# Square roots of the normalisations moved from ScalarE to VectorE in a decoder layer

**Profiler page.** How to read it: one execution, slowest core, us unless ns; L and a number is a source line. 1 busy time by engine, 2 the same in 40 slices (tenths; PEclk the granted TensorE clock), 3 DMA queues, 4 the chain that set the end, 5 groups by cost and what they waited for, 6 DMA issues and landing times.

```text
span 996.3 us, 16470 instructions
## 1 busy us (share of the span) xinstructions
PE 923.7 (93%) x4996; PEld 737.0 (74%) x4996; DVE 690.2 (69%) x1023; ACT 616.2 (62%) x1156; POOL 344.7 (35%) x423
## 2 busy tenths in 40 slices
PE   3499895899999999999999999888899999999997
PEld 3378784787878877788787777686677777777775
DVE  6457676788888888888888887457655555555554
ACT  2476673899889899898988998644222222222222
POOL 4244341242424323333333222362334344333340
PEclk9699997999999999999999999899999999999999
DMA  4000000000000000000000000200111111111111
GB/s 149 0 2 1 0 0 0 16 18 0 16 1 0 16 0 16 0 16 0 0 0 0 0 0 1 66 4 29 48 33 46 47 47 47 45 34 47 47 32 43
DMA packets 10778, 21.62 MB, mean 22 GB/s; under 512 B 2465, under 2 KB 5153, under 8 KB 10530
## 3 DMA queue, kind: packets, MB, share of 16 engines
q1 hardware_dynamic: 10754, 21.32, 7.1%
HBM read 20.27 MB, written 1.05 MB: 21 GB/s over the span
## 4 chain that ended last, share of the span: by engine, by line
PE 64%; DVE 15%; issue 11%; ACT 8%; POOL 1%; DVEq 0%; ACTq 0%; POOLq 0%
PE banks L1742 8%; PE banks L1740 8%; PE banks L1741 8%; PE banks L1504 6%; DVE nmax L1144 4%; PE banks L1515 3%; DVE pT_l L1150 3%; PE banks L1700 3%; PE banks L1516 3%; PE banks L1701 3%; PE banks L1702 3%; PE banks L1397 3%; PE banks L1494 3%; PE banks L1495 3%; DVE k_st L1139 2%
## 5 line engine op out<-in xcount | busy, mean ns | idle before, releaser
L1150 DVE TENSOR_TENSOR pT_l<-banks,pT_h 128x512 fp32r<-128x512 f32 x256 | 168.1, 686 | 60.1 <-ACT pT_h L764 55.8
L1144 DVE TENSOR_REDUCE nmax<-banks 128x1 f32<-128x1024 f32 x128 | 156.7, 1224 | 9.4 <-PE banks L1495 3.4
L1504 PEld LDWEIGHTS banks<-ident,probs 128*128 128x128 f32 x1024 | 121.3, 140 | 46.4 <-DVE pT_l L1150 22.1
L1504 PE MATMUL banks<-ident,probs 128*128 128x128 f32 x1024 | 149.9, 274 | 5.1 <-DVE pT_l L1150 2.6
L764 ACT ACTIVATE pT_h<-banks 128x512 fp32r<-128x512 f32 x256 | 144.6, 596 | 9.3 <-PE banks L1504 4.9
L758 ACT ACTIVATE probs<-banks,nmax 128x1024 f32<-128x1024 f32 x128 | 142.7, 1114 | 6.3 <-DVE nmax L1144 5.2
L1515 PE MATMUL banks<-pT_h,v_hl 128*128 128x512 f32 x256 | 120.5, 471 | 3.5 <-DVE pT_l L1150 3.3
L1740 PE MATMUL banks<-nT_h,wf_h 128*128 128x512 f32 x272 | 118.8, 437 | 1.6 <-DVE hid L1272 1.6
L887 ACT ACTIVATE hid_h<-hid 128x512 fp32r<-128x512 f32 x68 | 43.0, 632 | 123.6 <-DVE hid L1275 111.9
L534 POOL TENSOR_TENSOR o_all<-o_all,o_low 64x512 f32 (+1 forms) x32 | 41.2, 1288 | 205.8 <-ACT o_low L771 205.8
L1742 PE MATMUL banks<-nT_h,wf_l 128*128 128x512 f32 x272 | 107.5, 395 | 0.0
(11 more groups left out here) (238 smaller groups left out, 1972.5 us busy)
## 6 DMA issues: line engine op xcount, KB each, us to landing
wf_raw<-wf_dram SPq DMA_DIRECT2D x34, 384.0 KB, 3.0
wraw<-wx_dram SPq DMA_DIRECT2D x8, 384.0 KB, 3.1
x_sb<-x_dram SPq DMA_DIRECT2D x2, 512.0 KB, 4.1
ctxT<-ctxT_dram SPq DMA_DIRECT2D x1, 1024.0 KB, 6.9
out_dram<-y_out SPq DMA_DIRECT2D x4, 256.0 KB, 2.5
sel<-sel_dram SPq DMA_DIRECT2D x1, 768.0 KB, 6.2
wqkv<-wqkv_dram SPq DMA_DIRECT2D x1, 384.0 KB, 5.7
wp<-wp_dram SPq DMA_DIRECT2D x1, 256.0 KB, 6.0
```

Of the source, the lines that this page charges most:

```text
L1144: dve.tensor_reduce(nmax[:, h * QB + q:h * QB + q + 1], banks[:, S_BANK + 2 * (q % 2):S_BANK + 2 * (q % 2) + 2] .rearrange("p a n -> p (a ...
L1150: dve.tensor_tensor(pT_l[:, kb % 4], banks[:, PT_BANK + kb % 2], pT_h[:, kb % 4].bitcast(F32), ALU.subtract).then_inc(pTl_ok, 1)
L1504: mm = pe.transpose(banks[:, PT_BANK + kb % 2, q * P:(q + 1) * P], probs[:, h, q, kb * P:(kb + 1) * P], ident[:])
```

**Starting point.**

| what | us |
|---|---|
| busy PE / DVE / ACT / POOL, of the span | 93% / 69% / 62% / 35% |
| first layernorm: end of `ve` to first `xn` | 8.60 to 11.95 |
| head norms: end of the last sum to first use of the root's inverse | 34.88 to 39.02 |
| second layernorm: end of `ve` to first `xn` | 157.76 to 159.32 |
| third, batch 0: end of `ve` to first `xn`, with two scalings of 128x512 between | 660.72 to 666.09 |
| third, batch 1: end of `ve` to first `xn` | 678.90 to 680.19 |
| table loads of ScalarE for Sqrt or back to Exp, 1.28 us each, start | 0.75, 35.26, 153.41, 158.02, 634.07 |

**Reference program.**

```
x = x + attention(layernorm(x))            # x is 2 x 512 x 256, fp32
x = x + cross_attention(layernorm(x), ctx) # 16 heads, 1024 keys
x = x + moe(layernorm(x))                  # 2 shared + 32 routed experts, top 6

layernorm(x) = (x - mean) / sqrt(var + 1e-5)
# in attention, for each token and each of the 16 + 4 heads of 16 values:
q = q / (norm(q) + 1e-6);  k = k / (norm(k) + 1e-6)
softmax over a causal window of 128 keys
```

**Change tried.** A first guess of 1/sqrt(v) comes from two integer operations on the bits, and three Newton steps of three operations each follow, all on VectorE. In the layernorms the result is `rstd` itself. In the head norms it is multiplied by the sum of squares to give the root, and epsilon and the reciprocal follow. ScalarE's roots, the waits for them and the activations that brought the tables go; one Exp at the start of the kernel stays. In the third layernorm the root of a batch is now computed with its statistics (`measure3`), ahead of two scalings for batch 0, and no longer with its normalisation (`norm3`).

```diff
-            act.wait_ge(var_ok, 1)
-            act.activation(sd[:], ve[:], ACT.Sqrt).then_inc(sqrt_ok, 1)
+            act.wait_ge(ident_ok, 2)
+            act.activation(primer[:], ident[:, 0:1], ACT.Exp)
...
-            act.wait_ge(ss_ok, NT + TILES)
-            act.activation(s0[:], ss[:], ACT.Sqrt).then_inc(s0_ok, 1)
-
-            act.activation(primer[:], sd[:], ACT.Exp)
...
-            act.wait_ge(var2_ok, 1)
-            act.activation(sd[:], ve[:], ACT.Sqrt).then_inc(sqrt2_ok, 1)
-            act.activation(rsum[:, 0, 0, 0:1], ve[:, 0:1], ACT.Exp)
...
-            act.activation(sd[:, 0:1], ve[:, 0:1], ACT.Sqrt)
...
-                if v == 3:
-                    root3(0)
...
-            root3(1)
...
-            dve.tensor_scalar(ve[:], mv[:, :, 1], EPS_LN, None, ALU.add).then_inc(var_ok, 1)
-            dve.wait_ge(sqrt_ok, 1)
-
-            step(dve.reciprocal(sr[:], sd[:]))
-            step(dve.tensor_tensor(sr[:], sr[:], ve[:], ALU.mult))
-            step(dve.tensor_tensor(sd[:], sd[:], sr[:], ALU.add))
-            step(dve.tensor_scalar(sd[:], sd[:], 0.5, None, ALU.mult))
-            step(dve.reciprocal(rstd[:], sd[:]))
+
+            def root_of(y_, r_, v_, base):
+
+                step(dve.tensor_scalar(y_.bitcast(I32), v_.bitcast(I32), 1, None, ALU.logical_shift_right), base)
+                step(dve.tensor_scalar(y_.bitcast(I32), y_.bitcast(I32), -1.0, SEED, ALU.mult, ALU.add), base)
+                for _ in range(3):
+                    step(dve.scalar_tensor_tensor(r_, y_, -0.5, v_, ALU.mult, ALU.mult), base)
+                    step(dve.tensor_tensor(r_, r_, y_, ALU.mult), base)
+                    step(dve.scalar_tensor_tensor(y_, r_, 1.5, y_, ALU.add, ALU.mult), base)
+
+            def invert_root(part, base=0):
+
+                v_, r_, y_ = ve[:, part], sr[:, part], rstd[:, part]
+                step(dve.tensor_scalar(v_, mv[:, part, 1], EPS_LN, None, ALU.add), base)
+                root_of(y_, r_, v_, base)
+
+            invert_root(slice(0, NT))
...
-            dve.wait_ge(s0_ok, 1)
-
-            step(dve.tensor_scalar(s1[:], s0[:], 1e-30, None, ALU.max))
-            step(dve.reciprocal(s1[:], s1[:]))
-            step(dve.tensor_tensor(s1[:], s1[:], ss[:], ALU.mult))
-            step(dve.tensor_tensor(s1[:], s1[:], s0[:], ALU.add))
-            step(dve.tensor_scalar(s1[:], s1[:], 0.5, EPS_NORM, ALU.mult, ALU.add))
+            root_of(s0[:], s1[:], ss[:], 0)
+            step(dve.tensor_tensor(s1[:], s0[:], ss[:], ALU.mult))
+            step(dve.tensor_scalar(s1[:], s1[:], EPS_NORM, None, ALU.add))
             step(dve.reciprocal(s0[:], s1[:]))
...
-                part = slice(b * TILES, (b + 1) * TILES)
-                dve.tensor_scalar(ve[:, part], mv[:, part, 1], EPS_LN, None, ALU.add).then_inc(var3_ok, 1)
+                invert_root(slice(b * TILES, (b + 1) * TILES))
 
             def norm3(b):
-                part = slice(b * TILES, (b + 1) * TILES)
-                dve.wait_ge(sqrt3_ok, b + 1)
-                invert(part, 0)
```

More of the change, by code:

```diff
@@ L13 @@
 BF16 = mybir.dt.bfloat16
+I32 = mybir.dt.int32
+SEED = float(0x5f3759df)
 P = 128
@@ L71, in mk_decoder @@
         ve = sb("ve", [P, NT], F32)
-        sd = sb("sd", [P, NT], F32)
         sr = sb("sr", [P, NT], F32)
@@ L75, in mk_decoder @@
         xn = sb("xn", [P, 2, C], F32)
-        primer = sb("primer", [P, NT], F32)
+        primer = sb("primer", [P, 1], F32)
         nT_h = sb("nT_h", [P, KC, B * T], F32R)
@@ L248, in mk_decoder @@
         bias_ok = sem("bias_ok")
-        var2_ok = sem("var2_ok")
-        sqrt2_ok = sem("sqrt2_ok")
         xn2_ok = sem("xn2_ok")
@@ L255, in mk_decoder @@
         x2_ok = sem("x2_ok")
-        var3_ok = sem("var3_ok")
-        sqrt3_ok = sem("sqrt3_ok")
         xn3_ok = sem("xn3_ok")
@@ L304, in mk_decoder @@
         yn_ok = sem("yn_ok")
-        var_ok = sem("var_ok")
-        sqrt_ok = sem("sqrt_ok")
         rope_b = sem("rope_b")
@@ L315, in mk_decoder @@
         ss_ok = sem("ss_ok")
-        s0_ok = sem("s0_ok")
         qn_ok = sem("qn_ok")
@@ L840, in _ @@
                     spread_sums((i + 1) % 2 * 8 + i + 2 * j, j)
[L842 to L845, removed]
             def high_n(b, k):
@@ L1076, in _ @@
                 measure(TILES - 1)
[L1079 to L1101, removed]
             def norm_x2(tt):
@@ L1166, in half @@
                     max_x(head + 2, h, 0)
-            spread([(stats_ok, NT)], var2_ok, sqrt2_ok, 0, measured=True)
+            dve.wait_ge(stats_ok, NT)
+            for t in range(NT):
+                last = dve.bn_aggr(mv[:, t, :], stats[:, t, :])
+            step(last)
+            invert_root(slice(0, NT))
             dve.wait_ge(hl_ok, 2 * (NT + 2))
```

**Effect.** Run time went up by 0.96%.

The changed kernel took 1006.09 us, the median of four runs (1004.23 to 1006.79), against 996.27 us before (994.47 to 997.95): a ratio of 1.0096, 95% interval 1.0073 to 1.0118. On a second chip it took 1004.89 us against 997.73, ratio 1.0066 (1.0042 to 1.0090). It is slower by 7 to 10 us, about twice what was forecast. The profiled execution took 1006.79 us, span 1005.0 us.

What follows compares the result with a forecast made beforehand. TensorE, 93% busy, was taken to wait for VectorE at the five changed places, so longer roots are paid in full. Terms of 1.0, 0.8, 0.5, 1.5 and 0.4 sum to plus 4.2 us: 1000.8 us, range 997.2 to 1004.5.

Steps and rivals of the forecast that it cites:

- the main mechanism: At five places TensorE waits for VectorE, so what a root takes there is paid in full; eleven operations, 2.3 us.
- the head norms: Head norms' root: 4.14 us now, 5.7 us with eleven operations of 160 columns, product, sum and reciprocal; plus 1.5 us.
- batch 1 of the third layernorm: Third layernorm, batch 1: the stretch from the variances to the first tile is 1.29 us now; plus 1.0 us.
- the removed table loads: ScalarE's table loads lie beside other work or where nobody waits for ScalarE; their removal is given nothing.
- One reading behind it: At the table loads at 35.26 and 158.02 us, VectorE and TensorE were said to go on beside them.
- The first layernorm: First layernorm: 3.35 us now with a 1.20 us stall beside GpSimd; such stalls hit some new operations too; plus 0.5 us.
- the second: Second layernorm: the stretch from the variances to the first tile is 1.56 us now; plus 0.8 us.
- batch 0 of the third: Third layernorm, batch 0: loses a 0.7 us ScalarE wait, perhaps stalls, but delays two scalings by 2.3 us; plus 0.4 us.
- the forecast's case for no slowdown: GpSimd stalls vanish: first layernorm minus 1.0 us, third's batch 0 stretch falls by 1.7; leaves plus 0.6, 997.2 us.

**Why the prediction was wrong in size.**

The forecast was 4.2 us slower, at 1000.8 us with a range up to 1004.5; measured was 1006.09 against 996.27. The direction and the main mechanism were right (each operation of a root on VectorE is paid in full), the sum too small, at two steps: three terms were priced too low beside GpSimd, and TensorE's clock had no term.

**The main cause** is the length of the root on VectorE. Each layernorm root went from one ScalarE operation and five on VectorE to eleven dependent ones on VectorE, that of the head norms from one and six to fourteen, at five places that TensorE's work hangs on, and these places grew by 6.3 us in the trace, of the 8.7 us that it grew in all. With two of the three Newton steps taken out, and nothing else, the kernel ran in 997.12 us against 998.47 for the kernel before. The kernel before with four or five meaningless VectorE operations added behind each root lost as much as the change did within the noise (ratio 1.0076, 1.0045 to 1.0108, against 1.0066, 1.0042 to 1.0090, on the same chip).

**Right:** the head norms (forecast 1.5 us, measured 1.52) and batch 1 of the third layernorm (1.0 and 0.92), where GpSimd is idle and a sum of operation times is all there is. Right also that the removed table loads give nothing: with copies in place of the square roots in the kernel before, four loads were gone and the time was 997.98 us against 998.47 (ratio 0.9970 to 1.0008), with the head norms' stretch at 4.14 us in both. One reading behind it was off: at 35.26 us only VectorE goes on beside the load, while TensorE is idle for 11.26 us, until 44.56. It changed nothing, since VectorE needed nothing that stood behind the load.

**Mis-sized: the terms beside GpSimd.** The first layernorm was put at 0.5 us and measured 1.50 (2.17 in a second profile), the second at 0.8 and measured 1.4, batch 0 of the third at 0.4 and measured 0.98 (1.68). The forecast said that a stall beside GpSimd, as it had seen one of 1.20 us, will hit some of the eleven operations too, but for the first layernorm it added half a microsecond only, for the second none.

- First layernorm: the chain from the end of the variances' operation to the first normalisation grew by 0.71 us, near the forecast, with two Newton operations at 0.52 and 1.12 us in place of 0.17, where the kernel before had two stalled ones of 1.20 and 0.77. But the variances' operation ahead of it took 1.94 us in place of 0.17, and 0.98 us came back because the first normalisation no longer stalled. Part of this is chance and not the change: the stall depends on when GpSimd starts, and the kernel before with copies in place of its roots, whose chain is as long as before, started the transposes 0.86 us later.
- Second layernorm: the integer operation that multiplies took 0.62 us and a Newton operation 0.40, in place of 0.17.
- Batch 0 of the third: the root itself ran clean, and its stretch fell by 1.96 us, from 5.37 to 3.41, by more than the 1.7 that the forecast's case for no slowdown supposed. But the four normalisations behind it took 4.26 us in place of 1.38: the stall moved to the operations that now stood beside GpSimd's, and the reordering only shifted it.

**Missing: the clock.** The sum had no term for what a longer wait does to TensorE. Ahead of the last transposes its idle time went from 0.82 to 1.74 us, and the granted clock over the router's eight products fell from 1.00 to a mean of 0.53, from 0.40 to 0.63 us a product: 1.44 us. With eight extra products in that gap and the root unchanged, the clock stayed at 1.00 and the 1.44 us were gone; with the third layernorm's roots back on ScalarE they were gone too, and the kernel took 1001.65 us (ratio 1.0026). At batch 0 the clock cost something too, in one of two profiles: of the 1.68 us of the second profile 0.75 are products of the output projection at 0.42 us each in place of 0.28, with a granted clock of 0.50, which leaves 0.93 us beside GpSimd, as in the first profile.

**Left open:** 0.9 us of the trace's 8.7 lie in stretches without a root, and a second profile of the same kernel has -2.1 us there. TensorE's clock in single stretches differs between runs whatever the kernel: eight bias products took 5.2 or 3.7 us, and six query products of the cross attention 0.63 or 0.40 us each, in kernels with the same roots too. Why it differs was not found. The kernel with one Newton step gained 8.6 to 11.6 us on the changed one, where the operations and the slow products come to 8.4; in its trace 2.4 us of the gain on the kernel before lie in such stretches, these two among them.

**What to carry to other kernels.**

On a serial stretch a small vector operation costs mostly a fixed time (here, with its wait, 0.20 us at 4 and at 8 columns, and 0.36 at 160), so count dependent operations first and elements second: a root on ScalarE with a round trip of 0.3 to 0.5 us and five operations behind it beat a chain of eleven. Look up where the removed thing ends a wait before it is given a value; four table loads of 1.28 us were worth nothing that could be measured. Then add the two second-order terms: a small operation that stands beside GpSimd's SBUF work may last as long as the GpSimd instruction (a reciprocal did not), also when it stood there before the change; and a TensorE wait that grows by a microsecond may lower the clock of what follows.

**What the runs showed of the hardware.**

An operation of 128x8 took 0.17 us alone, or up to 2.75 us when it ran into GpSimd's operation: in the second profile of the changed kernel the integer shift started at 8.63 us and ended at 11.38, through GpSimd's 1.80 us subtraction and the fills behind it. Which operation is hit depends on when the weights' DMA lands, since GpSimd's first cast waits for that: the subtraction started between 8.04 and 9.33 us in these profiles, and with it the first layernorm's stretch moved by more than half a microsecond between runs of one kernel.

The clock of TensorE was at its upper level over the router's products after 0.82 us of idle time, transposes of 1.30 us and 1.41 us of idle time, and at its lower one after 1.74 us, the same transposes and the same 1.41 us. So 0.93 us of VectorE delay cost 2.4 us there.
